# A planned transformer layer: fewer and wider stack transfers, an added mask in the first groups, moments in three parts, and the maxima's rows on ScalarE's queue

### What does this kernel compute?

```python
B, T, C, H = 4, 2048, 256, 16      # as the kernel sees x: 8192 tokens of 256, heads of 16
q, k, v = heads(x @ Wq.T + bq), heads(x @ Wk.T + bk), heads(x @ Wv.T + bv)
att = softmax(where(causal, q @ k.T / sqrt(C), -inf))          # per batch and head
x = layernorm(x + merge(att @ v) @ Wo.T + bo)
s = max(max(abs(x), -1), 1e-6) / 127                            # int8 feed-forward
x_q = clip(round(x / s), -128, 127)
out = layernorm(x + (x_q @ weight_q.T) * s * weight_scale + bias)
```

### Which lines change?

- `load_stacks`: the q and k parts are kept in scratch by group, with the head innermost of a row (the projection weights and biases are put in the order dimension by head), and six transfers load what twelve did; `store_parts` issues two where it issued one.
- In groups 0 and 1 (`ADDED_MASK`) TensorE adds the mask to the diagonal tile with one more product, and VectorE takes a plain maximum.
- The q and k evictions of blocks 2 to 5 (`ACT_EVICTS`) are ScalarE's.
- `moments` is planned and issued in three parts.
- `rows_out` and `rows_in` are issued by ScalarE in all groups (before, in group 0 only).
- The plan counts 430 ns for each issue on SP's queue (before, 70), other durations for the transfers, and places the projections of later batches later and further apart.

The diff, its core:

```diff
+RUNS = [(0, 3), (3, 2), (5, 1)]
+ISSUE_NS = 430
+ACT_EVICTS = (2, 3, 4, 5)
+ADDED_MASK = (0, 1)
...
-    PLAN.add("sp", place, 70, dma_ns, task, needs)
+    PLAN.add("sp", place, ISSUE_NS * issues, dma_ns, task, needs)
...
-        on_dve(place - 1, 560, ("evict_qk", n, u), needs, ("qk", n, u))
+        if n in ACT_EVICTS:
+            on_act(place - 1, CH, ("evict_qk", n, u), needs, ("qk", n, u), 1)
+        else:
+            on_dve(place - 1, 560, ("evict_qk", n, u), needs, ("qk", n, u))
...
-    on_pool(a["mom1"], 3600, ("mom1", m), [("bn1", m, t) for t in range(TPC)])
+    for part in range(3):
+        on_pool(a["mom1"], 1200, ("mom1", m, part), [("bn1", m, t) for t in range(TPC)] + (
+            [("mom1", m, part - 1)] if part else []))
...
-    plan_projection(n, [NSTEP * G * b + 1 + (8 * j + k) * 3.7 for k in range(8)])
+    plan_projection(n, [NSTEP * G * b + 14 + (8 * j + k) * 4.15 for k in range(8)])
...
-            if g == 0:
-                PLAN.add("act", places[t], 70, 2400, ("rows_out", g, c), [("copy_rows", g, c)])
-                PLAN.add("act", places[t], 70, 2400, ("rows_in", g, c), [("rows_out", g, c)])
+            if g >= 0:
+                PLAN.add("act", places[t], 350, 3000, ("rows_out", g, c), [("copy_rows", g, c)])
+                PLAN.add("act", places[t], 350, 3000, ("rows_in", g, c), [("rows_out", g, c)])
             else:
                 on_sp(places[t] + 3, 300, ("rows_out", g, c), [("copy_rows", g, c)])
                 on_sp(places[t] + 4, 300, ("rows_in", g, c), [("rows_out", g, c)])
...
-        on_sp(place, 3900, ("stacks", g, c), needs)
+        on_sp(place, 2900, ("stacks", g, c), needs, 2 * len(RUNS))
...
-                for term, pair in enumerate(TERMS):
-                    for stack, scratch, part in zip((q_stack, k_stack), qk_parts, pair):
-                        rows = scratch[g * HG * HD:(g + 1) * HG * HD, c, part].rearrange("(h d) t -> d h t", d=HD)
-                        sp.dma_start(stack[term * HD:(term + 1) * HD, g % 2, c], rows
-                                     ).then_inc(stack_loaded[g % 2][c], 16)
+                for first, terms in RUNS:
+                    rows = slice(first * HD, (first + terms) * HD)
+                    q_rows = qk_parts[0][g, c, TERMS[first][0]].unsqueeze(0).broadcast_to([terms, HD, HG, CH])
+                    sp.dma_start(q_stack[rows, g % 2, c], q_rows).then_inc(stack_loaded[g % 2][c], 16)
+                    sp.dma_start(k_stack[rows, g % 2, c], qk_parts[1][g, c, 0:terms].rearrange("s d h t -> (s d) h t")
+                                 ).then_inc(stack_loaded[g % 2][c], 16)
...
+                    added = kc == c and a in ADDED_MASK
                     last = product(ps[:, 0:cols], q_stack[:KS, a % 2, c, h, i * P:(i + 1) * P],
-                                   k_stack[:KS, a % 2, kc, h, 0:cols], start=True, stop=True)
+                                   k_stack[:KS, a % 2, kc, h, 0:cols], start=True, stop=not added)
+                    if added:
+                        last = product(ps[:, i * P:cols], ident16[:], causal16[:], start=False, stop=True)
...
-                if kc < c:
-                    last = nc.vector.reduce_max(slot, ps, AX_X)
+                if kc < c or g in ADDED_MASK:
+                    last = nc.vector.reduce_max(slot, ps if kc < c else ps[:, 0:keys], AX_X)
```

More of the change, by code:

```diff
@@ L161, in run @@
                 if engine == "sp" and result:
-                    dma_free = max(dma_free, now + 1300) + result
+                    dma_free = max(dma_free, now + busy - ISSUE_NS + 1300) + result
                     seen[task] = dma_free + 700
@@ L198, in on_pool, with on_sp @@
     PLAN.add("pool", place, ns, ns + 60, task, needs, None, frees)
-def on_sp(place, dma_ns, task, needs=()):
-    PLAN.add("sp", place, 70, dma_ns, task, needs)
+def on_sp(place, dma_ns, task, needs=(), issues=1):
+    PLAN.add("sp", place, ISSUE_NS * issues, dma_ns, task, needs)
+ACT_EVICTS = (2, 3, 4, 5)
 def plan_projection(n, places):
@@ L230, in plan_projection @@
         on_pool(place + 3, 1160, ("part2", n, u), [("part1", n, u)])
-        on_sp(place + (4 if n >= NC else 1), 1920, ("store_parts", n, u), [("part2", n, u)])
+        on_sp(place + (4 if n >= NC else 1), 1920, ("store_parts", n, u), [("part2", n, u)], 2)
     for w in range(2):
@@ L257, in plan_final @@
     on_sp(a["inv_out"], 640, ("inv_out", m), [("recip", m)])
-    on_sp(a["inv_in"], 2560, ("inv_in", m), [("inv_out", m)] + ([("cap", prev)] if prev is not None else []))
+    on_sp(a["inv_in"], 2560, ("inv_in", m), [("inv_out", m)] + ([("cap", prev)] if prev is not None else []),
+          3)
     for w in range(2):
@@ L285, in plan_final @@
         on_pool(a["z2"] + w, 1190, ("z2", m, w), [("scale_ffn", m, w), ("xnb", m, w)])
-    on_pool(a["mom2"], 3600, ("mom2", m), [("bn2", m, t) for t in range(TPC)])
+    for part in range(3):
+        on_pool(a["mom2"], 1200, ("mom2", m, part), [("bn2", m, t) for t in range(TPC)] + (
+            [("mom2", m, part - 1)] if part else []))
     on_sp(a["store"], 2560, ("store", m), [("out", m, t) for t in range(TPC)])
@@ L316 @@
         needs = [("stacks", g, c)] if t == 0 or MAXT[t - 1][0] != c else []
-        on_pe(places[t], cols * 0.4167 + 3, ("sc", g, t), needs, ("sc", g, t))
-        on_dve(places[t], cols * 1.043 + 65, ("take", g, t), [("sc", g, t)], ("sc", g, t))
+        diagonal = kc == c
+        on_pe(places[t], cols * 0.4167 + 3 + 56 * (diagonal and g in ADDED_MASK), ("sc", g, t), needs, ("sc", g, t))
+        on_dve(places[t], cols * 1.043 + (150 if diagonal and g not in ADDED_MASK else 65), ("take", g, t),
+               [("sc", g, t)], ("sc", g, t))
         if t in MAX_END:
@@ L353 @@
             needs = [("rows_in", g, c)] if s in FIRST and h == 0 else []
+            if t == 0:
+                needs += [("w", 3), ("w", 4)]
             if t >= PS_RING:
@@ L378, in transformer_layer @@
 def transformer_layer(nc, x, Wq, bq, Wk, bk, Wv, bv, Wo, bo, wq8_words, wscale, fbias, out):
-    qk_parts = [nc.dram_tensor(f"{n}_parts", [B * C, NC, PARTS, CH], BF16).ap() for n in "qk"]
+    qk_parts = [nc.dram_tensor(f"{n}_parts", [GROUPS, NC, PARTS, HD, HG, CH], BF16).ap() for n in "qk"]
     v_scratch = nc.dram_tensor("v_scratch", [N, H * VW], F32).ap()
@@ L395, in transformer_layer @@
         causal = sb("causal", [P, CH], F32)
+        causal16 = sb("causal16", [P, P], BF16)
         wT = sb("wT", [P, 4, CC, C], F32)
@@ L515, in ring, with by_head, by_dimension @@
             return ring_ps[BANK[entry]]
+        def by_head(row):
+            return row.rearrange("p (x h d) -> p x d h", h=HG, d=HD)
+        def by_dimension(m):
+            return wT[:, m].rearrange("p i (x d h) -> p (i x) d h", h=HG, d=HD)
         def tokens(array, n):
@@ L552, in store_parts @@
                 sp.wait_ge(part2_ready, count(n, u))
-                sp.dma_start(qk_parts[u // CC][n // NC * C + (u % CC) * P:n // NC * C + (u % CC + 1) * P, n % NC],
-                             parts[:, u]).then_inc(parts_stored[u], 16)
+                for half in range(2):
+                    g = n // NC * G + 2 * (u % CC) + half
+                    sp.dma_start(qk_parts[u // CC][g, n % NC].rearrange("s d h t -> (d h) s t"),
+                                 parts[half * HG * HD:(half + 1) * HG * HD, u]).then_inc(parts_stored[u], 16)
             def store_v(n, w):
@@ L642, in _ @@
                 for m, b_ in enumerate((bq, bk)):
-                    sp.dma_start(bqk[:, m * CC:(m + 1) * CC],
-                                 b_.rearrange("(o p) -> p o", p=P)).then_inc(biases_loaded, 16)
+                    for k in range(G):
+                        sp.dma_start(bqk[k % 2 * HG * HD:(k % 2 + 1) * HG * HD, m * CC + k // 2],
+                                     b_[k * HG * HD:(k + 1) * HG * HD].rearrange("(h d) -> d h", h=HG)
+                                     ).then_inc(biases_loaded, 16)
             for dst, b_ in ((bv_all, bv), (bo_all, bo), (fscale_all, wscale), (fbias_all, fbias)):
@@ L658, in _ @@
         def _(pool):
-            for tile, value in ((ident, 0.0), (ident16, 0.0), (causal, 0.0)):
+            for tile, value in ((ident, 0.0), (ident16, 0.0), (causal, 0.0), (causal16, 0.0)):
                 nc.gpsimd.memset(tile[:], value).then_inc(const_fill, 1)
-            pool.wait_ge(const_fill, 3)
+            pool.wait_ge(const_fill, 4)
             for tile in (ident, ident16):
@@ L667, in _ @@
                                     ).then_inc(consts_ready, 1)
+            nc.gpsimd.affine_select(out=causal16[:], in_=causal16[:], compare_op=ALU.is_ge, fill=MASKED, base=0,
+                                    pattern=[[-1, P]], channel_multiplier=1).then_inc(consts_ready, 1)
             nc.gpsimd.memset(v_pad[:, :, :, HD:HD + 1], 1.0).then_inc(ones_ready, 1)
@@ L724, in mult, with moments @@
                                         ).then_inc(yT_ready, 1)
-            def moments(m, which):
```

(60 more changed lines are left out.)

12 lines of the change are left out of this document (6 added, 6 removed).

### What does the profiler show before the change?

One profiled execution on the slowest core, in us unless ns is written; L12 is line 12 of the kernel. 1 busy time (PEld: TensorE's weight loads), 2 busy tenths in 40 slices (PEclk: granted clock), 3 DMA queues, 4 the chain that ended last, 5 costly groups with the idle time before them and its releaser, 6 DMA issues. The chain is left out here.

```text
span 1887.9 us, 72246 instructions
## 1 busy us (share of the span) xinstructions
PE 1774.8 (94%) x29972; PEld 862.4 (46%) x29972; DVE 1601.9 (85%) x4124; ACT 1398.3 (74%) x2997; POOL 637.3 (34%) x1237
## 2 busy tenths in 40 slices
PE   7899999999899999999989999999989999999961
PEld 3334445555344444445444444445534454445421
DVE  4799888889899898889889898989989999999532
ACT  4347877777778788777777787877778777888861
POOL 5412213122335343331334262522232333311454
PEclk9989999999999999999999999999999999999975
DMA  7661413333243342415143351513233251401120
GB/s 228 184 138 63 132 57 89 98 90 101 62 111 113 86 137 70 148 59 122 40 105 101 106 153 41 131 68 98 84 87 86 62 114 39 130 15 38 44 86 29
DMA packets 168310, 176.72 MB, mean 94 GB/s; under 512 B 26992, under 2 KB 135024, under 8 KB 167984
## 3 DMA queue, kind: packets, MB, share of 16 engines
q1 hardware_dynamic: 166888, 171.42, 32.1%
q10 hardware_dynamic: 1096, 0.69, 0.1%
HBM read 103.61 MB, written 68.42 MB: 91 GB/s over the span
## 5 line engine op out<-in xcount | busy, mean ns | idle before, releaser
L950 ACT ACTIVATE probs<-banks 128x512 f32<-128x512 f32 (+3 forms) x2560 | 1194.6, 543 | 345.0 <-PE banks L796 338.2
L1021 DVE TENSOR_REDUCE max_part<-banks 128x1 f32<-128x512 f32 x1536 | 1001.6, 683 | 70.0 <-PE banks L796 64.2
L796 PE MATMUL banks<-q_stack,k_stack 99*32 99x512 bf16 (+3 forms) x10240 | 883.1, 350 | 12.2 <-ACT probs L950 7.0
L796 PE MATMUL banks<-k_stack,q_stack 96*32 96x512 bf16 (+3 forms) x10240 | 880.2, 352 | 9.8 <-DVE max_part L1021 3.6
L904 PE MATMUL banks<-probs,v_group 128*32 128x512 f32 (+3 forms) x5120 | 591.9, 532 | 26.8 <-POOL probs L690 26.1
L1024 DVE CUSTOM_DVE_ANT_0 masked_tile<-banks,causal 128x128 f32<-128x128 f32 (+3 forms) x1024 | 480.8, 483 | 44.3 <-PE banks L796 39.1
L796 PEld LDWEIGHTS banks<-q_stack,k_stack 99*32 99x32 bf16 x10240 | 298.7, 96 | 386.5 <-ACT probs L950 196.3
L796 PEld LDWEIGHTS banks<-k_stack,q_stack 96*32 96x32 bf16 x10240 | 301.7, 97 | 346.1 <-issue 131.9
L690 POOL TENSOR_SCALAR_AFFINE_SELECT probs<-probs 128x512 f32<-128x512 f32 x256 | 162.9, 638 | 723.3 <-ACT probs L950 692.4
L904 PEld LDWEIGHTS banks<-probs,v_group 128*32 128x32 f32 x5120 | 157.3, 110 | 107.8 <-POOL probs L690 38.8
L796 PE MATMUL banks<-xT,wT 128*32 128x512 f32 x1024 | 135.3, 618 | 0.4 <-ACT xT L962 0.4
(11 more groups left out here) (90 smaller groups left out, 829.8 us busy)
## 6 DMA issues: line engine op xcount, KB each, us to landing
q_stack<-q_parts SPq DMA_DIRECT2D x384, 64.0 KB, 3.0
k_stack<-k_parts SPq DMA_DIRECT2D x384, 64.0 KB, 3.1
v_scratch<-v_pad SPq DMA_DIRECT2D x32, 512.0 KB, 3.6
v_group<-v_scratch SPq DMA_DIRECT2D x64, 256.0 KB, 4.5
y_scratch<-o_sb SPq DMA_DIRECT2D x64, 256.0 KB, 4.3
q_parts<-parts SPq DMA_DIRECT2D x32, 384.0 KB, 3.0
k_parts<-parts SPq DMA_DIRECT2D x32, 384.0 KB, 3.5
x_in<-in_L_attn_x SPq DMA_DIRECT2D x18, 512.0 KB, 4.7
```

The lines of the kernel that those rows point to most:

```text
L796: last = nc.tensor.matmul(out[lo:hi], left[:, lo:hi], right, **flags)
L950: nc.scalar.activation(probs[:, s % PSLOTS, h, 0:w], st_ps[t % PS_RING][:, 0:w], ACT.Exp, scale=SCALE).then_inc(exps_done, 1)
L1021: last = nc.vector.reduce_max(slot, ps, AX_X)
```

### How fast was the old version?

| | before |
|---|---|
| time, median of 3 (lowest to highest) | 1886.75 us (1885.84 to 1887.5) |
| the profiled execution: time, span | 1889.7 us, 1887.9 us |
| mean granted clock of TensorE | 0.97 |
| TensorE (PE) busy | 1774.8 us, 94% |
| VectorE (DVE) busy | 1601.9 us, 85% |
| ScalarE (ACT) busy | 1398.3 us, 74% |
| GpSimd (POOL) busy | 637.3 us, 34% |

### What did the forecast say?

TensorE was taken to bound the kernel, so only its idle time and slow stretches could be won. The sum was 1886.75 - 12 + 4 - 17 + 3, about 1865 us, range 1838 to 1890.

### Faster or slower?

New time over old: 1.025, so slower.

The changed kernel takes 1935.1 us (median of 4, 1932.89 to 1935.67) against 1887.1 us for the kernel before on the same chip: a ratio of 1.025, 95% interval 1.0232 to 1.0268. The profiled execution spans 1933.0 us.

The account below looks back on a forecast made before the run.

Parts of the forecast that it names:

- Half the stack transfers, at 426 ns an issue, also shortens the way there: Start, 80 to 140 us: fewer stack transfers shorten the start; no separate size, part of the 12 us gain.
- a gain of 12 us at the start: 80 to 140 us: of about 16 us lost behind VectorE's first maxima, 12 us are won.
- 12 - 4 = 8: Two terms of the forecast sum: 12 us gained at the start, less 4 us added for the mask products.
- 10 us a group: Diagonal tiles, groups 0 and 1: plain maximum estimated at 400 ns replaces 483 ns masked operation and 82 ns read.
- the 4 us that the sum has for the added products: Groups 0 and 1: TensorE's extra products adding the mask to diagonal tiles, 4 us added to the time.
- 17 us in the middle, because GpSimd's moments hold up the masks: 200 to 1780 us: moments in three pieces let masks pass between, taking half of TensorE's losses, 17 us.
- the forecast 22 us: Whole kernel: net gain of all terms, from 1886.75 us to about 1865 us.
- Moving the rows' issues to ScalarE costs 3 us: Middle: 120 issues, 30 us on ScalarE, plus in-order waits for the first transfer; 3 us reach TensorE.
- The sentence on the other side: Most of 60 pairs: ScalarE's in-order wait for rows delays exponentials a microsecond, clock dips, 1900 us; slower given 0.14.
- The end stays: End of the kernel: a chain of small transfers and GpSimd work, forecast to stay, with no gain.

### Why was the prediction wrong?

**The main cause.** The prediction forecast 1865 us, faster; the kernel took 1935.1 us, 2.5% slower. The cause is the q side of the new stack loads. It repeats one part through a broadcast leading dimension of 3 or 2, and where a set with such transfers drains, a few of the 16 DMA engines are busy: shares of 0.19 and then 0.12, 3.0 and 1.9 engines. With only the q side loaded term by term again, all else as changed, the kernel took 1881.4 us, 0.9972 of the kernel before. With only the k side loaded term by term, as many issues, it took 1954.9 us, 1.0367 of it. With q loaded by term the set at 1508 us had no such end; its share was 0.72 in the first 2 us after its last issue and 0.03 in the next 2. The small packets mark the same two transfers: loading only q by term added 4800, 192 x 16 for the 192 transfers more and 64 x 27 besides, while doing so for k added exactly 192 x 16. At 16 for each of the four others, five of the changed set's 69 are left for the q transfers that repeat a part 3 and 2 times, where a pair of k transfers of the same sizes has 32. The count gives only the sum of the two. Which property of the repeated source keeps a transfer to so few engines was not shown.

**How it reached the end.** In the stack set looked at, 1.9 engines were still busy up to 6 us after its last issue (share 0.12), and what came behind such sets landed late: the loads of v after 10.3 us, the 12 KB of the maxima's rows after 4.1 us, where it was 4.8 and 2.5 us with q loaded by term (4.5 and 2.7 in the kernel before). The change had also put both transfers of those rows on ScalarE, which waits in order for the first to land, and the plan had allowed 3 us for that. ScalarE stood still for 55.8 us, and TensorE waited 49.2 us for its exponentials (7.0 us before). With the second transfer moved up to 12 places later in ScalarE's list and nothing else changed, the kernel took 1899.7 us, 1.0074 of the kernel before, so this path carries some 33 us. Where the rest goes stays open. Its trace is 16.0 us longer than the one with q loaded by term, and 4.8 us of them are lost by the end of group 0. For the others GpSimd, which waits in order for transfers too, is a candidate: in that kernel TensorE still waited 25.2 us for masks from 200 to 1800 us, with GpSimd waiting 20.2 us for y, against 6.0 and 7.1 us where q was loaded by term. But in the kernel before, which lost nothing, these waits were 22.0 and 26.3 us; the share was read from traces, not isolated.

Point by point:

- *"Half the stack transfers, at 426 ns an issue, also shortens the way there", part of a gain of 12 us at the start.* This is the step that failed. It priced a transfer by its issue alone and took the same bytes in fewer transfers for a gain; the landing was never asked about. The issue of a q transfer rose to 670 ns, the set looked at drained late, and at the end of group 0 the changed kernel was 2.0 us behind. With q loaded by term it was 4.8 us ahead there (9.0 us at the third of that group's four output evictions), where the sum had 12 - 4 = 8. The plain maximum was mis-sized too. It was put at 400 ns against 483 and an 82 ns read, 10 us a group; at widths of 128, 256, 384 and 512 it took 282, 417, 550 and 683 ns, and the masked operation 282, 416, 549 and 683. Only the read goes, at most 5 us for the 64 tiles of a group. No run shows the 4 us that the sum has for the added products; in the changed kernel's trace their 512 matmuls were busy for 31.7 us, all before 261 us, and what that cost in time was not isolated.
- *17 us in the middle, because GpSimd's moments hold up the masks.* This step failed too. The wait for masks did fall, from 22.0 to 8.4 us, but no run shows that the three parts did it. With the moments in one piece again, in the kernel whose second rows transfer was moved later, the time was not told apart (1904.1 us against 1899.7), and TensorE's wait for masks was the smaller, 3.4 us. In the kernel before, one of the longest waits for a mask (4.09 us, at 513 us) follows 8.50 us in which GpSimd waited for the y transfer; the moments come behind it. And the wait came back elsewhere: with q loaded by term the mask wait was 6.0 us and the wait for exponentials 15.3, against 22.0 and 3.9 before, so of the forecast 22 us some 5 were left (ratio 0.9972). None of them came from the middle: from the end of group 0 to that of group 15 the trace with q loaded by term took 1612.1 us, the one before 1609.3.
- *Moving the rows' issues to ScalarE costs 3 us.* By itself it cost nothing: the kernel before with that one part took 0.9989 of its time (0.9973 to 1.0006). The sentence on the other side had the right path, ScalarE waiting in order for the first transfer, and put 1900 us on it; but it left out what would make the rows late; behind the slow q transfers this wait carried some 33 us.
- *The end stays.* It did, to some 5 us: that much the changed kernel won after the last output eviction, with q loaded by term 4.1 us.

### What carries over to other kernels?

When transfers are merged, look at how they drain, not only at bytes and issues: here the sets with a source repeated 3 and 2 times ended on 3.0 and 1.9 of 16 engines (shares of 0.19 and 0.12), and the page of the profile showed it in the small packets (4800 more with q loaded by term, 3072 more for as many transfers more on the k side) and in the landing times of other transfers (10.3 us against 4.8 for the loads of v). An engine that issues a transfer and then waits in order for it should have more work between the two than the landing takes at its worst; here the plan had 3 us, the median landing took 4.1 us, and ScalarE stood still for 55.8 us. A wait that a profile puts down to an engine is worth following one step further: in the wait at 513 us the masks waited for GpSimd, and GpSimd had waited for a transfer.

### What did the runs show of the hardware?

- A stack set whose q side repeats its source 3 and 2 times ended at DMA shares of 0.19 and 0.12, 3.0 and 1.9 of 16 engines, in the changed kernel's sets at 1541 and 1555 us; with k loaded by term the shares of one set were 0.18 and 0.12. The set at 1508 us with q loaded by term did not end so: 0.72 in the first 2 us after its last issue, 0.03 in the next 2.
- The small packets of a stack set were 192 for twelve transfers of one term and 144 for nine with k wide, 16 for each transfer, and 69 for the six of the change: 16 for each of the four that repeat nothing leaves five for the two q transfers that do. Over 64 sets this gives the differences of 4800, 3072 and 7872 packets exactly.
- Rows on another queue than the stacks' landed late with them. The rows went out on ScalarE's queue and the stacks on SP's, and still the rows landed after 4.1 us (median) where the q side was wide and 2.5 us where it was not.
- A wider transfer took no longer to issue when its source was not repeated: 422 ns (median) for k transfers of 64 to 192 KB, where those of 64 KB took 426. For the q side, with repeated sources in two of three, it was 670 ns.
- VectorE's maximum with an added mask took as long as the plain one of the same width (416 and 417 ns at 256 columns); what it had besides was a read of its result, 83 ns.
